# Centred router weights for the late token sums, adjacency products ahead of the logits, and sorted rows between the first two gathers in a fused graph-attention and mixture-of-experts kernel

## The chip, the cores and the metric

The kernel runs on one core of one Trainium2 chip. The metric is the device time of one execution in microseconds (us); lower is better. All times below are us unless ns is written.

## What is computed

The input `x` is 32 graphs of 256 nodes with 128 features, in fp32. Two layers follow, each fed by a layer norm of `x` and added back to it. The reference, cut to what matters here:

```python
x = x + gnn(layernorm(x), W_lin, W_val, a, W_out, adj, src, dst)    # 256 edges, 4 heads
x = x + ffn(layernorm(x), Wr, br, W1, b1, W2, b2, gamma, beta)      # 8 experts, best 2 per graph

# gnn: for every edge and head
e = einsum('behd,hd->beh', leaky_relu(Xq[:, src] + Xq[:, dst], 0.2), a) + log(adj[src, dst] + 1e-8)
attn = exp(e - segment_max(e, src)); attn = attn / segment_sum(attn, src)
Y = segment_sum(attn * Xv[:, dst], src) @ W_out.T

# ffn: one routing decision for a graph
logits = mean(x, axis=1) @ Wr + br          # mean over the 256 nodes of the normed rows
top2 of softmax(softmax(logits) * capacity scale), weights by a softmax of the two
out = layer_norm(sum over the 2 experts of w * (gelu(x @ W1 + b1) @ W2 + b2) + x, gamma, beta)
```

The routing of every graph needs the mean over all nodes of the second layer norm, and the capacity scale needs the routing of all 32 graphs. So no expert can start before the last graph has passed the first layer.

## The kernel before, in words

It is written engine by engine: `pe` (TensorE), `dve` (VectorE), `act` (ScalarE), `pool` (GpSimd) and `sp` (SyncE, DMA issues) each have one list of instructions in program order, and semaphores tie them together. No scheduler moves anything. Work goes in 16 pairs of graphs, n = 0 to 15 (`NP = 16`, `G = 2` graphs a pair, `T = 4` tiles of 128 rows a pair). An fp32 matmul stands in the trace as two passes, so the trace counts twice as many as the code; one with fp32r operands is a single pass. Four stages follow each other.

**Opening.** The edge lists are ranked by source node: `before`, `rank`, `place`, `placed` and `hot` are tables of 0 and 1 on DVE and POOL. Two small groups of matmuls into bank 5 (in the `pe` list, behind `turn(3, 1)`) sort the edges: `ones_r` times `placed` gives `sorted_row`, and `place` times `edges_col_r` gives `sorted_col`. `edges_col_r` and `ones_r` are rounded copies that DVE makes (L793, L794).

**Attention turns.** `turn(i, r)` of each engine handles pair i - lag. For one pair: DVE takes statistics and means (L305, L311). POOL computes -mean (L296), var + eps (L279), the power -1/2 (L281, called rstd) and shift = -mean times rstd (L299). Tile 0 of the pair is normed by DVE from mean and rstd (`first_tiles`, L317, `Z_DVE = 1`), tiles 1 to 3 by ACT from shift and rstd (`normed_rows`, L501). ACT rounds to `z_hi` (L507), DVE makes the remainder `z_lo` (`low_half`, L709). PE multiplies both with `gather` (8 passes of 512 columns), ACT copies the result to `edge_sb` (L514), PE applies `w_lin` (8 passes of 136 columns), DVE clips and weighs it (L739) and sums it by head into `raw_logits` (`head_sums`, L751). In the same turn PE makes half of a pair of values (`value_rows`, 4 passes into bank 6), and when both halves stand, ACT copies them (`copy_v`, L494), since bank 6 is used for the next.

**Softmax.** In the last turns the adjacency's entries are picked and turned (`adj_turned`), and ACT takes their logarithm (L559). PE transposes `raw_logits` into bank 5 and adds `log_adj` to it by a second matmul into the same columns. DVE and ACT alternate over the softmax (L864 to L877, L562 to L568). PE meanwhile makes the values of the pairs 7 to 12, which stand before the transposes of `attn` (L1307) in its list.

**Second half of the layer, routing, experts.** For every pair DVE weighs the values (L909), PE spreads and projects them (`gather_y`, `project`), DVE adds them to `x`, and the second layer norm is taken: POOL's four small instructions again, then u = x times rstd + shift on DVE and ACT, and for the last pairs ACT or POOL alone (`scaled`, L593, and L454). PE transposes u (`turned`, L1327), ACT copies the transposes and gets the sums over the nodes with them (`copy_u`, L584). For the last three pairs (`LAST = 3`) the sums do not wait for that: PE computes them in `sum_rows` as shift summed by `ones` plus x times rstd, into bank 7. `stay_warm(k, bank)` is k matmuls of 256 columns whose result nobody reads. The sums times `router_sb` are the logits of the routing; after a chain of some twenty small instructions ACT loads its table for gelu (L638) and picks the experts' weights (L644), and the expert stage begins on PE.

The lines that set the order around the change are, in `sum_rows` and in the `pe` list behind it:

```python
pe.wait_ge(shift2_ready, n + 1)          # sum_rows: 2 shift matmuls, then 4 of x by rstd
sum_rows(NP - 3)
turned(NP - 5)
stay_warm(2, banks[0])
sum_rows(NP - 2)
turned(NP - 4)
stay_warm(2, banks[0])
sum_rows(NP - 1).then_inc(usum_ready, 1)
```

## Time and profile before

| what | value |
|---|---|
| time, median of 3 runs | 262.47 |
| lowest and highest of the 3 | 255.21, 263.85 |
| the profiled execution's own time | 255.17 |
| its span, from first to last instruction | 253.1 |
| PE busy | 236.5 (93% of the span) |
| DVE, ACT, POOL busy | 198.3, 188.4, 149.3 |
| share of PE in the chain that ended last | 80% |
| granted TensorE clock, mean | 0.991 |

The own time is 2.07 above the span; that is what lies around the instructions. The span divides into the opening (0 to about 15), the attention turns (to 65), the softmax (to 75), the second half of the layer (to 124), the routing (to 138) and the experts (to the end). A busy share near 1 on PE says that PE's list sets the pace there; where PE is idle, the row behind the gap names what it waited for.

### The profile page before, as it was taken

Reading aid. Unit: us, or ns where it says so; the run is one execution under the profiler, and the core shown is the slowest. Engines: PE = TensorE matmul, PEld = TensorE weight load, DVE = VectorE, ACT = ScalarE, POOL = GpSimd, SP = SyncE. Lnnn points to the kernel's source line nnn. Section 1 sums busy time; section 2 is a strip of 40 time slices with the busy share of each in tenths; the row PEclk is TensorE's granted clock in tenths of the full one; section 3 lists DMA queues with packets and bytes.
Section 4 is the critical chain, followed back from the end, with each engine's and each line's share of the span. In section 5 each row is a group of like instructions: output and inputs, shape, how many; then the busy total and the mean of one; then the engine's idle time right before and its main releaser. Section 6 shows DMA issues by size and latency. Waiting matters only on the chain.

```text
span 253.1 us, 6284 instructions
## 1 busy us (share of the span) xinstructions
PE 236.5 (93%) x1739; PEld 222.1 (88%) x1740; DVE 198.3 (78%) x756; ACT 188.4 (74%) x452; POOL 149.3 (59%) x250
## 2 busy tenths in 40 slices
PE   6889999999899999999898999999999999999940
PEld 5778888889899999999886899999999999999940
DVE  3999999998662899999805248788888888888885
ACT  4589999998174257766868998888888888887310
POOL 5556555555000388787970247777777777777622
PEclk9999999999999999999999999999999999999996
DMA  4996000000000000000000161111111111111111
GB/s 140 353 352 281 1 0 3 0 0 4 0 0 4 0 0 3 0 1 4 0 0 3 37 256 44 44 41 41 41 41 41 41 41 39 37 35 40 38 62 43
DMA packets 10339, 13.38 MB, mean 53 GB/s; under 512 B 936, under 2 KB 9808, under 8 KB 9936
## 3 DMA queue, kind: packets, MB, share of 16 engines
q1 hardware_dynamic: 10320, 13.15, 15.0%
q8 instruction: 9, 0.15, 0.2%
q14 instruction: 10, 0.08, 0.1%
HBM read 8.93 MB, written 4.21 MB: 52 GB/s over the span
## 4 chain that ended last, share of the span: by engine, by line
PE 80%; DVE 10%; POOL 4%; issue 2%; DMA 1%; ACT 1%; DVEq 0%; SPq 0%; POOLq 0%
PE psum L1168 78%; POOL rstd L281 2%; PE psum L1327 2%; DMA edges_col_i<-in_edges_col 1%; DVE stats L305 1%; DVE stats L1059 1%; DVE psum L1047 1%; DVE part_sum L1047 1%; DVE psum L1071 1%; DVE x_sb L1079 1%; POOL u L480 0%; POOL x_sb L483 0%; DVE mean_var L311 0%; DVE mean_var L1065 0%; DVE u L756 0%
## 5 line engine op out<-in xcount | busy, mean ns | idle before, releaser
L1168 PE MATMUL psum<-w_sb,hT 128*128 x512 | 62.3, 275 | 0.1
L666 ACT ACTIVATE hT<-psum,b_sel 128x256 f32<-128x256 f32 x128 | 50.1, 473 | 14.6 <-PE psum L1168 13.5
L1168 PEld LDWEIGHTS psum<-w_sb,hT 128*128 128x128 f32 x512 | 59.9, 192 | 0.2 <-issue 0.2
L1168 PE MATMUL psum<-z_hi,w_sel 128*128 128x256 f32 x256 | 53.2, 291 | 0.0
L281 POOL TENSOR_TENSOR rstd<-var_eps,minus_half 128x4 f32<-128x4 f32 x46 | 48.2, 1049 | 3.6
L1168 PEld LDWEIGHTS psum<-z_hi,w_sel 128*128 128x128 f32 x256 | 41.6, 189 | 0.4 <-issue 0.3
L644 ACT CAST w_sel<-w_parts 128x512 fp32r x64 | 36.7, 635 | 0.0
L1168 PE MATMUL psum<-z_lo,w_sel 128*128 128x256 f32 x128 | 36.0, 281 | 0.0
L296 POOL TENSOR_TENSOR minus_mean<-mean_var,minus_one 128x4 f32<-128x4 f32 x32 | 6.4, 201 | 49.9 <-DVE mean_var L311 49.1
L427 POOL TENSOR_TENSOR z_lo<-edge_sb,z_hi 128x512 fp32r<-128x512 f32 x16 | 20.6, 1285 | 18.8 <-ACT z_hi L600 18.8
L1168 PE MATMUL psum<-spread,b_bc 128*128 128x256 f32 x128 | 30.4, 380 | 0.2 <-issue 0.2
L305 DVE BATCH_NORM_STATS2 stats<-x_sb 128x6 f32<-128x128 f32 (+1 forms) x128 | 27.4, 275 | 0.1
L483 POOL TENSOR_TENSOR x_sb<-x_sb,beta_sb 128x512 f32 (+1 forms) x16 | 20.5, 1284 | 11.3 <-DVE b_rows L1033 11.3
L1168 PE MATMUL psum<-w_sel,z_hi 128*128 128x512 f32 x64 | 26.6, 415 | 0.6 <-DVE z_lo L709 0.6
L1168 PEld LDWEIGHTS psum<-spread,b_bc 128*128 128x128 f32 x128 | 23.1, 190 | 2.8 <-issue 0.3
L1168 PE MATMUL psum<-w_sel,z_lo 128*128 128x512 f32 x64 | 25.2, 393 | 0.0
L1047 DVE SCALAR_TENSOR_TENSOR part_sum<-psum,weight_bc,u 128x256 f32<-128x256 f32 x32 | 15.4, 481 | 11.6 <-PE psum L1168 11.4
L1168 PEld LDWEIGHTS psum<-z_lo,w_sel 128*128 128x128 f32 x128 | 24.3, 190 | 0.0
L501 ACT ACTIVATE b_bc<-x_sb,shift,rstd 128x128 f32 (+1 forms) x48 | 20.3, 492 | 4.9 <-POOL shift L299 4.9
L1079 DVE SCALAR_TENSOR_TENSOR x_sb<-psum,rstd,x_sb 128x128 f32 (+1 forms) x64 | 18.2, 344 | 6.6 <-POOL rstd L281 5.0
L578 ACT COPY b_bc<-psum 128x512 f32<-128x512 f32 x16 | 9.4, 588 | 18.1 <-PE psum L1168 18.1
L1071 DVE SCALAR_TENSOR_TENSOR psum<-psum,mean_var,gamma_sb 128x128 f32<-128x128 f32 x64 | 19.7, 354 | 1.2
(170 smaller groups left out, 474.7 us busy)
## 6 DMA issues: line engine op xcount, KB each, us to landing
x_sb<-in_x SPq DMA_DIRECT2D x7, 512.0 KB, 8.7
out_y<-x_sb SPq DMA_DIRECT2D x14, 256.0 KB, 2.1
b_bc<-b_hbm SPq DMA_DIRECT2D x1, 1792.0 KB, 6.6
hT<-in_w SPq DMA_DIRECT2D x1, 1024.0 KB, 7.3
w_sb<-in_w SPq DMA_DIRECT2D x1, 1024.0 KB, 9.8
x_sb<-in_x SPq DMA_DIRECT2D x2, 256.0 KB, 3.8
out_y<-x_sb SPq DMA_DIRECT2D x4, 128.0 KB, 1.7
adj_sb<-in_adj SPq DMA_DIRECT2D x1, 256.0 KB, 4.8
```

Of the source, the lines that this page charges most:

```text
L281: nc.gpsimd.tensor_tensor(cut(rstd, s, T), cut(var_eps, s, T), minus_half[:, :], ALU.pow).then_inc(scale_ready, 1)
L305: last = nc.vector.bn_stats(cut(stats, s, T * 6, t * 6, 6), src[:, t * D:(t + 1) * D])
L427: nc.gpsimd.tensor_tensor(cut(uT_lo, s, G * N), cut(uT_sb, n, G * N), cut(uT_hi, s, G * N).bitcast(f32), ALU.subtract).then_inc(uT_lo_read ...
L483: nc.gpsimd.tensor_tensor(pair, pair, beta_sb[:].unsqueeze(1).to_broadcast([P, T, D]), ALU.add).then_inc(x_beta_ready, 1)
L501: last = nc.scalar.activation(cut(z, s * T + t, D), cut(x_sb, n, T * D, t * D, D), ACT.Identity, bias=cut(shift, s, T, t, 1), scale=cut(rs ...
L578: nc.scalar.copy(cut(yT, s, G * N), banks[s]).then_inc(y_copied, 1)
L644: last = nc.scalar.copy(cut(w1_sel, (s * G + g) * TOP + k, 2 * EW) .rearrange("p (h e) -> p h e", h=2), chosen)
L666: last = nc.scalar.activation(cut(hT, ((s * G + g) * TOP + k) * FC + c, N), banks[2 * g + k][:, c * N:(c + 1) * N], ACT.Gelu, bias=b1_sel[ ...
L1047: nc.vector.scalar_tensor_tensor(out=part if k == 0 else src, in0=src, scalar=cut(weight_bc, n, G * TOP, g * TOP + k, 1), in1=cut(u, n, T ...
L1071: last = nc.vector.scalar_tensor_tensor(out=summed(s, t), in0=summed(s, t), scalar=cut(mean_var, s, 2 * T, 2 * t, 1), in1=gamma_sb[:], op0 ...
L1079: return nc.vector.scalar_tensor_tensor(out=tile, in0=summed(s, t), scalar=cut(rstd, s, T, t, 1), in1=tile, op0=ALU.mult, op1=ALU.add)
L1168: return nc.tensor.matmul(out_, lhsT, rhs, start=start, stop=stop)
```

## The change

Seven edits in four places:

- **Opening.** `edges_col_r` and `ones_r` are made by POOL instead of DVE, ahead of its first turn. `placed` is made by DVE behind `first_tiles(1, 1)` instead of behind `low_half(1, 1)`. PE's sorting matmuls stand before `turn(3, 1)` instead of behind it, and the `stay_warm(1, ...)` there is gone. For the pairs 1 and 2 DVE norms two tiles and ACT two (`first_act`).
- **POOL's layer norm.** The product -mean stands behind the power instead of ahead of both, with a semaphore of its own, `minus_mean_ready`.
- **Softmax.** PE's last full turn leaves out its `value_rows` (second half of pair 6); they come behind the logits' products, and ACT's `copy_v` of pair 6 behind the logarithm. `log_adj`'s matmuls stand ahead of those of `raw_logits`. DVE sums pair 14 by head before it clips pair 15, graph by graph.
- **Router and late sums.** A new matmul of `ones` by `router_sb` and one DVE instruction give `router_centred` = router minus its mean over the features. The routing product uses it, so the late sums need no mean taken off: `sum_rows` loses its two shift matmuls and waits for rstd alone. The transposes of pair 12 stand ahead of the sums of pair 14, and of four `stay_warm` matmuls one is left. Two tiles of pair 13 go from ACT to POOL, ahead of the eight that POOL has.

The core of the diff:

```diff
+        def first_act(n):
+            return 2 * Z_DVE if isinstance(n, int) and 1 <= n < 3 else Z_DVE
...
             mean = cut(mean_var, s, 2 * T).rearrange("p (t k) -> p t k", k=2)[:, :, 0]
-            nc.gpsimd.tensor_tensor(cut(minus_mean, s, T), mean, minus_one[:, :], ALU.mult)
             layer_norm_scale(pool, n, s, done)
+            nc.gpsimd.tensor_tensor(cut(minus_mean, s, T), mean, minus_one[:, :],
+                                    ALU.mult).then_inc(minus_mean_ready, 1)
             pool.wait_ge(scale_ready, done + n + 1)
+            pool.wait_ge(minus_mean_ready, done + n + 1)
...
+            nc.gpsimd.tensor_copy(edges_col_r[:], edges_col_f[:]).then_inc(rounded_ready, 1)
+            nc.gpsimd.tensor_copy(ones_r[:], ones[:]).then_inc(rounded_ready, 1)
...
-            for n in range(NP - LAST + 1, NP):
+            for n in range(NP - LAST, NP):
                 pool.wait_ge(shift2_ready, n + 1)
-                for t in range(T):
+                for t in range(C if n == NP - LAST else 0, T):
...
-            turn(NP + 2, 0, NP // 2 - 2)
+            turn(NP + 2, 0)
             act.wait_ge(adj_turned, 1)
             nc.scalar.activation(log_adj[:], banks[7][:, 0:K], ACT.Ln, bias=log_eps[:]).then_inc(log_adj_ready, 1)
+            copy_v(V_EARLY - 2, V_BANK)
             copy_v(V_EARLY - 1, V_BANK)
...
-            scaled(NP - 3, slot(NP - 3), 0)
+            scaled(NP - 3, slot(NP - 3), 0, C)
...
-            dve.wait_ge(q_ready, NP)
+            head_sums(NP - 2, 0)
             dve.wait_ge(logits_ready, NP - 2)
-            clipped_rows(NP - 1, 1, 0)
-            head_sums(NP - 2, 0)
-            dve.wait_ge(q_ready, NP + 1)
-            clipped_rows(NP - 1, 1, 1)
             for g in range(G):
+                dve.wait_ge(q_ready, NP + g)
+                clipped_rows(NP - 1, 1, g)
                 graph_sums(NP - 1, 1, g)
...
+            dve.wait_ge(router_summed, 1)
+            nc.vector.scalar_tensor_tensor(out=router_centred[:], in0=banks[4][:, 0:X], scalar=-1.0 / D,
+                                           in1=router_sb[:], op0=ALU.mult, op1=ALU.add)
...
+            value_rows(V_EARLY - 2, G - 1, V_BANK)
             pe.wait_ge(v_copied, V_EARLY - 1)
             for g in range(G):
                 value_rows(V_EARLY - 1, g, V_BANK)
+            pe.wait_ge(params_in, PARAMS)
+            mm(banks[4][:, 0:X], ones[:], router_sb[:]).then_inc(router_summed, 1)
             late_values(0, V_SOFTMAX)
...
-                pe.wait_ge(shift2_ready, n + 1)
-                for c in range(C):
-                    mm(banks[7][:, at:at + G], ones[:],
-                       cut(shift, s, T).rearrange("p (g c) -> p c g", g=G)[:, c], c == 0, False)
+                pe.wait_ge(scale_ready, NP + n + 1)
...
             turned(NP - 5)
-            stay_warm(2, banks[0])
+            turned(NP - 4)
             sum_rows(NP - 2)
-            turned(NP - 4)
-            stay_warm(2, banks[0])
+            stay_warm(1, banks[0])
             sum_rows(NP - 1).then_inc(usum_ready, 1)
-            mm(banks[6][0:B, 0:X], usum[:], router_sb[:]).then_inc(routing_products, 1)
+            mm(banks[6][0:B, 0:X], usum[:], router_centred[:]).then_inc(routing_products, 1)
```

How the instructions stand, at two places. First PE's list around the softmax. `w_sel` is the memory that `place` lies in, `attn` that of `raw_logits`, and `nets_sb,edge_sb` are value rows. Before:

```order
L1168 MATMUL psum<-u,edge_sb 128x136 x4
L1168 MATMUL psum<-adj_edge,w_sel 128x1 x4
L1168 MATMUL psum<-ident,attn 128x128
L1168 MATMUL psum<-ident,log_adj 128x128
L1168 MATMUL psum<-ident,attn 128x128
L1168 MATMUL psum<-ident,log_adj 128x128
L1168 MATMUL psum<-nets_sb,edge_sb 128x128 x24
L1307 MATMUL psum<-ident,attn 128x128 x2
```

And in the changed kernel:

```order
L1178 MATMUL psum<-u,edge_sb 128x136 x4
L1178 MATMUL psum<-adj_edge,w_sel 128x1 x4
L1178 MATMUL psum<-ident,log_adj 128x128 x2
L1178 MATMUL psum<-ident,attn 128x128 x2
L1178 MATMUL psum<-nets_sb,edge_sb 128x128 x6
L1178 MATMUL psum<-router_sb,ones 128x8
L1178 MATMUL psum<-nets_sb,edge_sb 128x128 x20
L1323 MATMUL psum<-ident,attn 128x128 x2
```

What moved: the two `log_adj` matmuls come first; two value matmuls more stand behind the logits (the second half of pair 6), the router's product stands between the values of pair 7 and the rest, and the last full turn has two value matmuls less.

Second, PE's list from the last projections of the layer to the router's product. `ident,u` is `turned` and `rstd,x_sb` is `sum_rows`. Before:

```order
L1168 MATMUL psum<-nets_sb,b_bc 128x128 x8
L1327 MATMUL psum<-ident,u 128x128 x8
L1168 MATMUL psum<-shift,ones 128x2 x2
L1168 MATMUL psum<-rstd,x_sb 128x1 x4
L1327 MATMUL psum<-ident,u 128x128 x4
L1168 MATMUL psum<-count_row,ones 128x256 x2
L1168 MATMUL psum<-shift,ones 128x2 x2
L1168 MATMUL psum<-rstd,x_sb 128x1 x4
L1327 MATMUL psum<-ident,u 128x128 x4
L1168 MATMUL psum<-count_row,ones 128x256 x2
L1168 MATMUL psum<-shift,ones 128x2 x2
L1168 MATMUL psum<-rstd,x_sb 128x1 x4
```

And in the changed kernel:

```order
L1178 MATMUL psum<-nets_sb,b_bc 128x128 x8
L1343 MATMUL psum<-ident,u 128x128 x8
L1178 MATMUL psum<-rstd,x_sb 128x1 x4
L1343 MATMUL psum<-ident,u 128x128 x8
L1178 MATMUL psum<-rstd,x_sb 128x1 x4
L1178 MATMUL psum<-count_row,ones 128x256
L1178 MATMUL psum<-rstd,x_sb 128x1 x4
L1178 MATMUL psum<-router_centred,usum 32x8
L1343 MATMUL psum<-ident,u 128x128 x4
```

What moved: the shift matmuls are gone, the transposes of pair 12 stand right behind those of pair 11, and one keep-warm matmul is left of four.

## Rows read from the trace of the kernel before

**Rows 1.** The chain of work that ended last: start, us, what. Its longest piece.

```profile
141.67 91.68 PE psum L1168 x794
```

**Rows 2.** Timeline of DVE, opening: start, us, engine, line, operation, out<-in, [idle before <-releaser].

```profile
12.44 0.35 DVE L317 TENSOR_SCALAR b_bc<-x_sb,mean_var,rstd 128x128 f32<-128x128 f32 x1 [0.28 <-POOL rstd L281]
...
14.67 0.69 DVE L709 TENSOR_TENSOR z_lo<-b_bc,z_hi 128x512 fp32r<-128x512 f32 x1 [0.32 <-ACT z_hi L507]
...
15.49 0.73 DVE L796 TENSOR_SCALAR w_sel<-count_row,rank,edges_col_f 128x256 fp32r<-128x256 f32 x2
...
18.52 0.69 DVE L709 TENSOR_TENSOR z_lo<-b_bc,z_hi 128x512 fp32r<-128x512 f32 x1
```

**Rows 3.** Timeline of PE, opening.

```profile
15.46 0.47 PE L1168 MATMUL psum<-w_sel,z_hi 128*128 128x512 f32 x1 [0.63 <-DVE z_lo L709]
...
18.68 0.48 PE L1168 MATMUL psum<-w_sel,ones_r 128*128 128x256 f32 x2
...
19.36 0.48 PE L1168 MATMUL psum<-w_sel,z_hi 128*128 128x512 f32 x1
```

**Rows 4.** Timeline of PE, from the last full turn to the transposes of attn.

```profile
61.06 0.61 PE L1168 MATMUL psum<-nets_sb,edge_sb 128*128 128x128 f32 x4
61.42 0.47 PE L1168 MATMUL psum<-w_sel,z_hi 128*128 128x512 f32 x1
...
67.14 0.46 PE L1168 MATMUL psum<-ident,attn 128*128 128x128 f32 x2 [0.51 <-DVE attn L845]
...
68.11 5.57 PE L1168 MATMUL psum<-nets_sb,edge_sb 128*128 128x128 f32 x48
73.52 0.41 PE L1307 MATMUL psum<-ident,attn 128*128 128x128 f32 x2
```

**Rows 5.** Timeline of ACT, the same stretch.

```profile
61.70 0.59 ACT L494 COPY edge_sb<-psum 128x512 f32<-128x512 f32 x1 [0.61 <-PE psum L1168]
...
66.67 0.26 ACT L559 ACTIVATE log_adj<-psum,log_eps 128x2 f32<-128x2 f32 x1 [1.61 <-PE psum L1168]
...
73.02 0.42 ACT L568 ACTIVATE attn<-seg_sum 128x256 f32<-128x256 f32 x1 [0.49 <-DVE seg_sum L877]
```

**Rows 6.** Timeline of DVE: the last head sums.

```profile
66.28 0.77 DVE L845 TENSOR_REDUCE attn<-u 128x8 f32<-128x272 f32 x2
```

**Rows 7.** Timeline of POOL: layer norm of pair 13, and its eight tiles.

```profile
122.72 0.20 POOL L296 TENSOR_TENSOR minus_mean<-mean_var,minus_one 128x4 f32<-128x4 f32 x1
...
123.15 1.01 POOL L281 TENSOR_TENSOR rstd<-var_eps,minus_half 128x4 f32<-128x4 f32 x1
...
127.76 3.48 POOL L454 TENSOR_SCALAR u<-x_sb,rstd,shift 128x128 f32<-128x128 f32 x8
```

**Rows 8.** Timeline of PE, the late sums and the last transposes.

```profile
124.58 0.58 PE L1168 MATMUL psum<-shift,ones 128*128 128x2 f32 x4 [0.80 <-POOL shift L299]
125.02 1.03 PE L1168 MATMUL psum<-rstd,x_sb 128*128 128x1 f32 x8
...
126.39 1.03 PE L1168 MATMUL psum<-count_row,ones 128*128 128x256 f32 x4
...
130.21 1.03 PE L1168 MATMUL psum<-rstd,x_sb 128*128 128x1 f32 x8
...
133.31 1.09 PE L1327 MATMUL psum<-ident,u 128*128 128x128 f32 x8
```

**Rows 9.** Timeline of ACT: end of pair 10's copy, and the gelu table.

```profile
126.27 0.20 ACT L584 ACTIVATION_READ_ACCUMULATOR edge_sb<-psum 128x1 f32 x1
...
135.27 1.28 ACT L638 ACT_TABLE_LOAD   x1
```

**Rows 10.** The page's granted clock of TensorE in 40 slices (tenths).

```profile
PEclk9999999999999999999999999999999999999996
```

**Rows 11.** Windows: stretch, us, busy (count) of PE, PEld, DVE, ACT, POOL; PEclk, DMA, GB/s.

```profile
248.00:249.00 1.00, 0.00 (x0) 0.00 (x0) 0.93 (x6) 0.00 (x0) 0.00 (x0) 0.79 0.00 0
```

**Rows 12.** Keep-warm passes at the start: min/median/max ns, first and last start.

```profile
L1168 PE MATMUL psum<-count_row,ones x6: 634/634/796, 2.4 to 4.7; 128*128 128x256 f32 x6
```

More of the change, by code:

```diff
@@ L1248, in _ @@
             last.then_inc(sorted_ready, 1)
-            for i in range(4, NP + 1):
+            pe.wait_ge(nets_in, 32)
+            turn(3, 1)
+            for i in range(4, NP):
                 turn(i, i % 2)
```

60 lines of the change are left out of this document (30 added, 30 removed).

## The prediction

> **What bounds the kernel now.** I read the chain of waits first: its longest piece is 91.68 of the expert stage, all PE [rows 1]. The change leaves that stage alone; it can only start it earlier or later. So I read backwards: what starts it, and where is PE idle before it? The timelines of PE show few gaps. One stands in the opening, where PE waits 0.63 for z_lo at 15.46 [rows 3]. One stands ahead of the logits' transposes, 0.51 at 67.14 [rows 4]. One stands ahead of the late sums, 0.80 at 124.58, with POOL's shift as releaser [rows 8]. Behind it runs a serial chain (sums, routing, table load at 135.27 [rows 9]) in which every engine is short of work. In the softmax, PE is not idle where it seems to have time: 48 passes of value rows run from 68.11 without a break to the transposes of attn at 73.52, and ACT has attn ready at 73.02 + 0.42 = 73.44 [rows 4, 5]. The two are level, so a pass added to PE between them moves the end by its own length.
>
> **Opening.** DVE is the engine that decides when the second gather starts (z_lo of pair 1 at 14.67, which had waited 0.32 for ACT) [rows 2]. Ahead of that z_lo the change puts one more tile, 0.27 to 0.35, and the two `placed` tables, 0.65 to 0.73 [rows 2]; it takes off about 0.15, because rstd comes earlier by one POOL product of 0.20 less its overlap [rows 7], which shortens the 0.28 of waiting at 12.44 [rows 2]. ACT is done earlier (two tiles instead of three), so the 0.32 of idle is eaten first: 0.27 + 0.65 - 0.15 - 0.32 = 0.45. PE starts its second gather at 15.91 instead of 15.46 [rows 3]. The sorting products, 19.36 - 18.68 = 0.68 [rows 3], now lie in the gap ahead of it, so the third gather could start at 18.68 + 0.45 = 19.13 instead of 19.36. It needs z_lo of pair 2. That stood at 18.52 [rows 2], and DVE, which loses its casts but has a second extra tile there, brings it only some 0.1 earlier. I take -0.1. Ends: -0.68 if the sorting leaves the path whole, +0.45 if the later start is never made up. No row shows the two casts on POOL; between a POOL product of 0.20 and a tile of 0.44 each [rows 7] they fit or nearly fit ahead of its first turn, and both ends hold them. The keep-warm matmul taken out there filled waiting.
>
> **Softmax.** Leaving out half a pair's value rows brings PE's last gather earlier by at most 61.42 - 61.06 = 0.36 [rows 4]; z_lo allows 0.33. All behind moves with it. The logarithm, ready at 66.93 [rows 5], is then ready at 66.60. The logits, which PE had waited for, come earlier still: beside the 0.33, one of the two head sums in 0.77 [rows 6] is done before the last graph's clipping. So the logarithm is now last, PE starts at 66.65 instead of 67.14, and putting its products first gains nothing by itself. That is -0.49.
>
> Then comes the moved half pair, and it brings a new wait. It writes bank 6, and pair 7's values go to the same bank, so PE must stand until ACT has copied pair 6. The row of before has this sequence with other work on PE beside it: 4 passes from 61.06, ACT's copy from 61.70 for 0.59 [rows 4, 5]. With some 0.05 back to PE that is 0.64 + 0.59 + 0.05 = 1.28 from the first of these passes to the first of pair 7, and nothing in PE's list may pass. The router's product behind pair 7 is two passes at 5.41 / 48 = 0.11 [rows 4], 0.22. The rest of the list is as before. Sum: -0.49 + 1.28 + 0.22 = +1.0 at the transposes of attn, 74.5 instead of 73.5. The softmax itself is not late: its start moves by -0.49, and the copy of pair 7 ahead of exp on ACT costs back some 0.8, so attn is ready near 73.8, still ahead of PE. Ends: +0.2 if the hand-over costs no more than its 4 passes (-0.49 + 0.45 + 0.22), +1.5 if the head start of 0.49 is lost as well. The one new DVE instruction lies in its waits for ACT; no row shows it, at 0.77 for two head sums of more elements [rows 6] it is 0 to 0.4, and 0 here. From 75 to 124 PE is the pace again, so I keep the +1.0 until the late sums.
>
> **Late sums and routing** (times of before, without that +1.0). POOL's rstd of pair 13 ends at 123.15 + 1.01 = 124.16 [rows 7]. The product ahead of it is gone (-0.15), while the longer hand-over of the two pairs before it gives back 0.1; PE starts at 124.2 instead of 124.58 [rows 8]. The three shift sums, 125.02 - 124.58 = 0.44 each [rows 8], are gone. Sums of pair 13 take 0.9 (1.03 less overlap), pair 11's transposes 0.45: 125.6. Pair 12's transposes reuse the bank that ACT copies for pair 10 until 126.47 [rows 9]: a new wait of 0.9, so 126.55 to 127.0. Sums of pair 14 to 127.9, one keep-warm matmul of 0.43 (half of the 4 passes at 126.39 [rows 8]) to 128.35, sums of pair 15 to 128.35 + 1.03 = 129.38, against 130.21 + 1.03 = 131.24 [rows 8]. The sums are earlier by 1.86.
>
> What is late next? POOL. It had 8 tiles in 3.48 from 127.76 [rows 7], 0.435 each. It now has 10, begins 0.2 later (its layer norms hand over 0.05 slower each), and ends at 127.98 + 4.35 = 132.33. PE's last four transposes need the last tile. Before, they were the second half of the eight at 133.31 [rows 8], so at 133.75, and the table load followed at 135.27 [rows 9], 1.52 later. Now 132.43 + 1.52 = 133.95. The gain of the sums is cut from 1.86 to 1.3; with ACT free for that copy at once I take 1.35. Ends: 0.7, if the tiles take 0.48 each beside DVE's work and start 0.2 later still; 1.86, if the last transposes are hidden.
>
> **Sum.** -0.1 + 1.0 - 1.35 = -0.45. The profiled execution took 255.17 in a span of 253.1, so I expect a span near 252.65 and an own time near 254.7. Its own time stands at the low end of the runs shown (255.21), 7.3 below their median. No row tells where the others lose it, so I carry the difference over: 262.47 - 0.45 = 262.0.
>
> **What the clock could do.** The granted clock is at full level in all slices but the last [rows 10]; it falls at 248, where PE has nothing left to do [rows 11]. No gap inside the kernel, up to the 0.80 at 124.58 [rows 8], was followed by a fall. The Trainium skill (TensorE: Matmul & The Clock Gate, Part 1) says that the chip lowers the clock to half when TensorE has been little used and raises it only after sustained work. By that rule this change, which takes keep-warm work out and adds gaps of 0.8 and 0.9, speaks against itself, and it is the last rival below.
>
> **Rivals.**
> 1. The routing gain arrives whole and the hand-over is partly covered. For it: ACT is idle behind the logarithm, so the copy starts at once. Against it: PE's list is strictly ordered, and POOL's last tile is a plain sum of rows. Time: -0.1 + 0.5 - 1.86 = -1.5, or 261.0.
> 2. Slower than before: POOL decides the routing. Place: the last transposes at 132.4. Price: each 0.1 that POOL ends later is 0.1 of the table load. With 0.7 of gain instead of 1.35 the sum is +0.2, and 0.3 with an opening that gains nothing, so 262.8. It decides from an end of POOL's tiles past 132.8. For it: POOL's power takes 1.01 in one row and its small product 0.20 [rows 7], it has no idle time between, and two tiles more stand ahead. Against it: in the row of before the eight tiles ran beside an idle DVE, as they will now.
> 3. The clock falls in the routing. Passes of 256 columns start 0.43 apart at the start of the kernel (634 ns each [rows 12]) and 0.22 apart later [rows 8], so half speed costs as much again. That start has the printed clock at full level, so this print alone does not prove the contrary. Passes on the path from 126.5 to the experts are about 3 to 4, and the first 3 of the experts would run slow as well, half of that in work: +3.5 on the forecast, 265.5, also slower than before.
>
> **How the numbers follow.** Forecast 0.55, rival 1 0.17, rival 2 0.20, rival 3 0.08. The likeliest case alone spans -1.7 to +0.8, the ends of its terms not all falling together. A measurement of this kernel can tell about 2%, 5.2, from no change, and the first three cases lie within 1.5 of none. But the runs of one kernel spread over 8.6. The range must hold a median at either end of that spread: 255.17 - 2.0 = 253.2 below, 263.85 + 0.75 = 264.6 above. Faster by over 2%: 0.05, only if the runs fall otherwise. Slower: 0.07, most of rival 3. Within: 0.88.
>
> **What would show it.** Right, if PE has a gap of 0.8 between two groups of value rows near 68 with ACT's copy as releaser, if the transposes of attn start 0.9 to 1.1 later, if PE waits some 0.9 for ACT ahead of pair 12's transposes, if the sums end 1.9 earlier relative to that, and if PE waits for POOL's tiles ahead of its last transposes. Wrong, if the transposes of attn are not later than 73.7, if POOL's ten tiles are done before PE asks, if the second gather starts by 15.5, or if the granted clock falls anywhere before the last slice.

## The result, and the profile after

| | before | changed |
|---|---|---|
| executions run beside each other | 255.21, 255.60, 262.47, 263.85 | 258.27, 258.95, 259.25, 260.24 |
| median | 259.04 | 259.1 |
| profiled execution: own time, span | 255.17, 253.1 | 259.25, 257.5 |
| mean granted clock of it | 0.991 | 0.969 |
| PE, DVE, ACT, POOL busy | 236.5, 198.3, 188.4, 149.3 | 239.4, 199.2, 187.2, 155.2 |

The ratio of changed to before is 1.014, with an interval of 1.0096 to 1.0185; it leaves out the two slow executions of before, above 262, which alone make the two medians of the table agree. So the changed kernel is slower than before by some 3.6. That is within 2%, as forecast, but the forecast was -0.45.

The span of the profiled execution is 4.4 longer. Each row below is the start of one instruction that both timelines have, and the last column is what was lost or won since the row above.

| where | before | changed | later by | since the row above |
|---|---|---|---|---|
| DVE's first instruction | 4.30 | 4.76 | 0.46 | +0.46 |
| fourth gather | 22.75 | 23.69 | 0.94 | +0.48 |
| projections of the last full turn | 60.13 | 61.89 | 1.76 | +0.82 |
| first product of the logits' transposes | 67.14 | 68.42 | 1.28 | -0.48 |
| transposes of attn | 73.52 | 76.35 | 2.83 | +1.55 |
| router's product | 131.59 | 132.44 | 0.85 | -1.98 |
| gelu's table load | 135.27 | 137.52 | 2.25 | +1.40 |
| first product of the experts | 137.81 | 141.04 | 3.23 | +0.98 |
| their longest piece in the chain | 141.67 | 145.63 | 3.96 | +0.73 |

The first row is not the change: DVE starts when the edge lists have landed. In the other profiled executions of the study it starts at 4.25 to 4.43, and once at 4.77, with both openings among them.

The page of the changed kernel, its second part: PE's busy tenths in 40 slices, and the granted clock.

```profile
PE   6789999999899999999989999999999999999950
...
PEclk9999999999999999999975999999999999999995
```

The line of before has no digit under 9 ahead of its last slice [rows 10]. Here two slices in the middle, each 6.4 long, show 7 and 5. The prediction had named this among the signs of its being wrong. The windows say where (us of busy time and count for PE, PEld, DVE, ACT, POOL, then the clock):

```profile
129.00:131.00 2.00, 1.68 (x14) 1.65 (x15) 0.00 (x0) 1.98 (x11) 1.78 (x6) 1.00 0.00 0
131.00:132.00 1.00, 1.00 (x10) 0.97 (x8) 0.00 (x0) 0.62 (x2) 1.00 (x3) 1.00 0.00 0
132.00:133.00 1.00, 0.65 (x5) 0.57 (x6) 0.34 (x3) 0.00 (x0) 1.00 (x4) 0.57 0.00 0
133.00:136.00 3.00, 3.00 (x14) 2.32 (x13) 1.43 (x10) 1.11 (x4) 2.18 (x6) 0.50 0.00 0
136.00:138.00 2.00, 2.00 (x10) 1.40 (x8) 1.36 (x10) 1.71 (x5) 0.00 (x0) 0.50 0.00 0
138.00:141.00 3.00, 3.00 (x10) 2.12 (x9) 1.11 (x7) 2.99 (x7) 0.00 (x0) 0.50 0.00 0
141.00:142.00 1.00, 1.00 (x5) 0.91 (x4) 0.00 (x0) 1.00 (x3) 0.00 (x0) 0.50 0.07 16
142.00:143.00 1.00, 1.00 (x9) 1.00 (x8) 0.00 (x0) 0.12 (x1) 0.00 (x0) 0.81 0.00 0
```

The clock is at its upper level (2.4 GHz) until 132.2, at the lower (1.2 GHz) for ten microseconds, and up again once the experts' products run. Note that PE shows as fully busy at the lower level: its passes are simply longer, so a busy share of 1 does not say that all is well. PE's timeline over the late sums and the routing (start, us, engine, line, operation, out<-in, [idle before <-releaser]):

```profile
127.00 1.02 PE L1178 MATMUL psum<-rstd,x_sb 128*128 128x1 f32 x8 [0.41 <-POOL rstd L287]
...
129.32 0.66 PE L1343 MATMUL psum<-ident,u 128*128 128x128 f32 x4 [0.81 <-ACT edge_sb L595]
129.82 0.95 PE L1178 MATMUL psum<-rstd,x_sb 128*128 128x1 f32 x8
...
131.14 0.95 PE L1178 MATMUL psum<-rstd,x_sb 128*128 128x1 f32 x8
132.44 0.24 PE L1178 MATMUL psum<-router_centred,usum 128*32 128x8 f32 x2 [0.35 <-DVE usum L959]
132.62 1.12 PE L1343 MATMUL psum<-ident,u 128*128 128x128 f32 x4
...
134.72 1.97 PE L1343 MATMUL psum<-ident,u 128*128 128x128 f32 x8
...
139.53 2.08 PE L1178 MATMUL psum<-count_row,ones 128*128 128x256 f32 x4
141.04 0.78 PE L1178 MATMUL psum<-z_hi,w_sel 128*128 128x256 f32 x1
```

Up to the router's product this is what was forecast: PE released by rstd instead of shift, a wait of 0.81 for ACT ahead of pair 12's transposes, all sums earlier. From there every pass of PE is slow until 142. The eight transposes take 1.97, before 1.09 [rows 8], and the four keep-warm passes ahead of the experts 2.08. In the timeline of before these four, at 136.78, took 1.13.

PE's timeline around the softmax, and ACT's:

```profile
69.38 0.61 PE L1178 MATMUL psum<-nets_sb,edge_sb 128*128 128x128 f32 x4
70.67 1.16 PE L1178 MATMUL psum<-nets_sb,edge_sb 128*128 128x128 f32 x8 [0.68 <-ACT edge_sb L504]
71.66 0.29 PE L1178 MATMUL psum<-router_sb,ones 128*128 128x8 f32 x2
...
76.35 0.38 PE L1323 MATMUL psum<-ident,attn 128*128 128x128 f32 x2
```

```profile
70.03 0.59 ACT L504 COPY edge_sb<-psum 128x512 f32<-128x512 f32 x1 [1.71 <-PE psum L1178]
...
75.27 0.42 ACT L579 ACTIVATE attn<-seg_sum 128x256 f32<-128x256 f32 x1 [0.49 <-DVE seg_sum L887]
```

From the first passes into bank 6 to those of pair 7 it is 70.67 - 69.38 = 1.29. ACT has attn ready at 75.69, and PE turns it at 76.35: PE is the later one, as forecast.

What was not forecast lies in the attention turns. The timelines of POOL and of DVE in one of them:

```profile
49.28 0.73 POOL L303 TENSOR_TENSOR minus_mean<-mean_var,minus_one 128x4 f32<-128x4 f32 x1
50.15 0.20 POOL L307 TENSOR_TENSOR shift<-minus_mean,rstd 128x4 f32<-128x4 f32 x1
```

```profile
49.26 0.69 DVE L720 TENSOR_TENSOR z_lo<-b_bc,z_hi 128x512 fp32r<-128x512 f32 x1
```

The small product -mean, which now stands behind the power, falls into DVE's z_lo and ends 0.06 behind it. The view of one tile gives minimum, median and maximum of its 32 instructions in ns, first for the changed kernel, then for before:

```profile
L303 POOL TENSOR_TENSOR minus_mean<-mean_var,minus_one x32: 194/202/1036, 9.3 to 130.3; 128x4 f32<-128x4 f32 x32
L307 POOL TENSOR_TENSOR shift<-minus_mean,rstd x32: 199/201/467, 9.7 to 130.7; 128x4 f32<-128x4 f32 x32
```

```profile
L296 POOL TENSOR_TENSOR minus_mean<-mean_var,minus_one x32: 197/201/203, 7.5 to 126.1; 128x4 f32<-128x4 f32 x32
L299 POOL TENSOR_TENSOR shift<-minus_mean,rstd x32: 200/204/765, 9.1 to 127.6; 128x4 f32<-128x4 f32 x32
```

In six of the turns the product takes 0.70 to 0.75, and shift comes only behind it, 0.40 behind the end of z_lo here. In before it is shift itself that stands beside z_lo, at 0.43 to 0.44 in most turns, and it ends 0.06 behind z_lo. The largest numbers of both views, 1036 and 765, are from the turn at 22, where DVE has a second instruction with two inputs (`same`) just ahead of z_lo in the changed kernel's timeline and in that of before.

From one pair's projections to the next is 3.22 in before, eleven times from 24.71 on. Here it is 3.20 to 3.23 eight times and 3.54, 3.54 and 3.47 in between, 0.85 more in all.

### The profile page after: what moved, and what is told of

Its sections match the earlier page's. It is cut to its first block, busy times and chain, and to the rows that moved or that the text cites. A ratio compares the mean times of both kernels' runs of the same rounds, so it can differ in the third digit from the quotient of the medians.

```text
span 257.5 us, 6283 instructions
## 1 busy us (share of the span) xinstructions
PE 239.4 (93%) x1721; PEld 223.8 (87%) x1722; DVE 199.2 (77%) x757; ACT 187.2 (73%) x448; POOL 155.2 (60%) x254
## 4 chain that ended last, share of the span: by engine, by line
PE 82%; DVE 8%; POOL 3%; ACT 2%; issue 2%; DMA 1%; SPq 0%; POOLq 0%; DVEq 0%
PE psum L1178 79%; PE psum L1343 3%; DMA edges_col_i<-in_edges_col 1%; POOL rstd L287 1%; DVE stats L313 1%; DVE stats L1069 1%; DVE psum L1057 1%; DVE part_sum L1057 1%; DVE x_sb L1089 1%; ACT edge_sb L595 1%; DVE psum L1081 1%; ACT u L604 1%; POOL u L490 0%; POOL x_sb L493 0%; POOL var_eps L285 0%
## 5 line engine op out<-in xcount | busy, mean ns | idle before, releaser
L1178 PE MATMUL psum<-z_hi,w_sel 128*128 128x256 f32 x256 | 54.4, 296 | 0.0
L287 POOL TENSOR_TENSOR rstd<-var_eps,minus_half 128x4 f32<-128x4 f32 x46 | 49.2, 1069 | 3.6
L1178 PEld LDWEIGHTS psum<-z_hi,w_sel 128*128 128x128 f32 x256 | 42.6, 194 | 0.2
L285 POOL TENSOR_TENSOR var_eps<-mean_var,ln_eps 128x4 f32<-128x4 f32 x46 | 9.8, 213 | 50.9 <-DVE mean_var L319 44.5
L511 ACT ACTIVATE b_bc<-x_sb,shift,rstd 128x128 f32 (+1 forms) x46 | 19.5, 489 | 7.1 <-POOL shift L307 7.1
## 6 DMA issues: line engine op xcount, KB each, us to landing
out_y<-x_sb SPq DMA_DIRECT2D x14, 256.0 KB, 2.1
x_sb<-in_x SPq DMA_DIRECT2D x2, 256.0 KB, 4.1
adj_sb<-in_adj SPq DMA_DIRECT2D x1, 256.0 KB, 5.2
```

Source lines behind the costliest of these rows:

```text
L285: nc.gpsimd.tensor_tensor(cut(var_eps, s, T), var, ln_eps[:, :], ALU.add).then_inc(var_eps_ready, 1)
L287: nc.gpsimd.tensor_tensor(cut(rstd, s, T), cut(var_eps, s, T), minus_half[:, :], ALU.pow).then_inc(scale_ready, 1)
L511: last = nc.scalar.activation(cut(z, s * T + t, D), cut(x_sb, n, T * D, t * D, D), ACT.Identity, bias=cut(shift, s, T, t, 1), scale=cut(rs ...
L1178: return nc.tensor.matmul(out_, lhsT, rhs, start=start, stop=stop)
```

## The experiments

Two questions: what made the clock fall, and where the rest went. Theory A says that the keep-warm matmuls taken out (three of four in the late sums) let it fall. The other suspects were the hand-over through bank 6 in the softmax, POOL's order (theory C) and the opening. Eleven kernels ran, each beside runs of before on the same chip. The mean clock of an execution tells how much of it ran at the lower level: the three profiled executions without a fall have 0.988 to 0.991, those with one 0.956 to 0.984.

**The changed kernel with keep-warm work put back.**

```diff
             turned(NP - 5)
+            stay_warm(2, banks[0])
             turned(NP - 4)
             sum_rows(NP - 2)
-            stay_warm(1, banks[0])
+            stay_warm(2, banks[0])
```

> The changed kernel with four keep-warm matmuls again (two ahead of pair 12's transposes, two ahead of pair 15's sums) instead of one. Theory A (the clock falls to half at 132 because the keep-warm work is gone): the granted clock stays at 1.00 through the routing, the sums end no earlier than now (the first two lie in a wait of 0.81, the others cost 0.45), and the first expert matmul starts about 2.5 to 3 earlier: time 256.0 to 256.9 where the changed kernel has 259. Theory B (the clock falls because of the new gaps at 69.9 and 77.6, or by chance): still half clock in the routing, time 259 or 0.4 more.

Measured: 256.51, 257.58, 261.46 and 261.81; the profiled one has a span of 255.8 and a mean clock of 0.984. Its windows:

```profile
136.00:138.00 2.00, 1.83 (x11) 1.20 (x11) 1.16 (x8) 1.97 (x5) 0.00 (x0) 1.00 0.00 0
138.00:139.00 1.00, 1.00 (x5) 0.73 (x3) 0.22 (x3) 1.00 (x4) 0.00 (x0) 0.59 0.00 0
139.00:141.00 2.00, 2.00 (x10) 2.00 (x10) 0.64 (x5) 1.90 (x4) 0.00 (x0) 0.50 0.04 8
141.00:142.00 1.00, 1.00 (x8) 1.00 (x8) 0.00 (x0) 0.16 (x1) 0.00 (x0) 0.70 0.00 0
```

The fall comes six microseconds later and lasts three instead of ten. That speaks for A in part: three more matmuls helped, but did not hold the clock. The two executions above 261, with mean clocks of 0.962 and 0.968, say that worse falls still occur. POOL's ten tiles, with the routing at full clock, can be read here too, in the timelines of PE and POOL:

```profile
134.12 1.35 PE L1343 MATMUL psum<-ident,u 128*128 128x128 f32 x8
130.42 4.33 POOL L464 TENSOR_SCALAR u<-x_sb,rstd,shift 128x128 f32<-128x128 f32 x10
```

The tiles end at 134.75, after PE has begun its last transposes, and these take 1.35 instead of 1.09 [rows 8]: PE waits for the last tile, as forecast. From the router's product to the table load it took 136.30 - 132.29 = 4.01, before 135.27 - 131.59 = 3.68 [rows 9].

**The changed kernel with POOL's order as before.**

```diff
+            nc.gpsimd.tensor_tensor(cut(minus_mean, s, T), mean, minus_one[:, :], ALU.mult)
             layer_norm_scale(pool, n, s, done)
-            nc.gpsimd.tensor_tensor(cut(minus_mean, s, T), mean, minus_one[:, :],
-                                    ALU.mult).then_inc(minus_mean_ready, 1)
             pool.wait_ge(scale_ready, done + n + 1)
-            pool.wait_ge(minus_mean_ready, done + n + 1)
```

> The changed kernel with POOL's product -mean ahead of the power again. Theory C (behind the power this product falls into DVE's two-input z_lo and is held up, then shift comes 0.14 later still, so ACT and z_lo lose their slack): shift ends within 0.1 of the end of DVE's z_lo instead of 0.4 behind it, the three turns of 3.5 become 3.22, and the last full turn's gather starts 0.8 earlier against the start of DVE's first instruction; rstd comes 0.15 later, so the late sums start 0.4 later. If the clock still falls, time about 0.4 to 0.6 below the changed kernel. Rival D (the loop is slower because the opening left DVE and ACT out of step): no change in the turns, time the same or 0.3 more.

Measured: 258.09 to 259.15 in four executions, ratio 1.0111 (0.9992 to 1.0231). Every turn is 3.22 again, and the transposes of attn stand at 75.16 instead of 76.35 (0.49 of that is the earlier start of DVE, so 0.70 is the edit's). The 0.4 to 0.6 expected of the time did not come: the clock now falls at 129.2 and again at 146.2, and the median is 259.03.

**The changed kernel with the values of pair 6 back in the last full turn.**

```diff
-            turn(NP, 0, False)
+            turn(NP, 0)
...
-            value_rows(V_EARLY - 2, G - 1, V_BANK)
...
-            copy_v(V_EARLY - 2, V_BANK)
```

> The changed kernel with the half pair of values in the last full turn again and its copy on ACT there. Theory E (the new hand-over through bank 6 costs PE 0.83 and is on the path): no gap of PE behind the logits' products, transposes of attn 0.9 earlier against the last full turn's gather (1.28 less, 0.36 more ahead). Time 0.9 less, if the clock behaves as in the changed kernel. Rival (the softmax chain hides the gap): transposes not earlier by more than 0.3. If the granted clock stays full here, the gap at 69.9 has a part in the fall.

Measured: 260.29 to 262.16, ratio 1.02 (1.007 to 1.033), so slower than the whole change. Its timeline of PE has no gap where pair 7 begins:

```profile
69.16 1.06 PE L1177 MATMUL psum<-nets_sb,edge_sb 128*128 128x128 f32 x8
70.05 0.29 PE L1177 MATMUL psum<-router_sb,ones 128*128 128x8 f32 x2
70.19 4.71 PE L1177 MATMUL psum<-nets_sb,edge_sb 128*128 128x128 f32 x40
74.74 0.38 PE L1321 MATMUL psum<-ident,attn 128*128 128x128 f32 x2
```

The hand-over is gone: from the logits' transposes to those of attn it takes 74.74 - 68.19 = 6.55, with it 76.35 - 68.42 = 7.93. The saving is real, 0.7 net at that point (74.74 against 75.45 in the first run, which has the same opening and DVE start). Yet the end is later, and the windows say why:

```profile
127.00:128.00 1.00, 0.28 (x2) 0.28 (x3) 0.11 (x2) 1.00 (x7) 0.78 (x4) 0.93 0.00 0
128.00:129.00 1.00, 1.00 (x7) 1.00 (x6) 0.00 (x0) 0.62 (x4) 0.90 (x2) 0.50 0.00 0
129.00:135.00 6.00, 5.65 (x24) 4.96 (x24) 0.84 (x5) 2.29 (x9) 4.49 (x11) 0.50 0.00 0
135.00:142.00 7.00, 7.00 (x26) 5.28 (x25) 3.40 (x22) 5.19 (x12) 0.00 (x0) 0.50 0.01 2
142.00:144.00 2.00, 2.00 (x10) 1.91 (x10) 0.00 (x0) 0.82 (x2) 0.00 (x0) 0.50 0.00 0
```

The clock fell at 127.8, right behind the wait of 0.81 for ACT ahead of pair 12's transposes, which here ends at 127.72, and stayed down for some 17. This is the trap of judging an edit by the total: a part that is worth -0.7 came out at +1.8 against the whole change (medians 260.86 and 259.1) because the moment of the fall moved.

**The changed kernel with the opening as before.**

```diff
-            return 2 * Z_DVE if isinstance(n, int) and 1 <= n < 3 else Z_DVE
+            return Z_DVE
...
-            nc.gpsimd.tensor_copy(edges_col_r[:], edges_col_f[:]).then_inc(rounded_ready, 1)
-            nc.gpsimd.tensor_copy(ones_r[:], ones[:]).then_inc(rounded_ready, 1)
```

(and the sorting matmuls and `placed` where before has them)

> The changed kernel with the opening as before (casts and placed tables on DVE behind z_lo of pair 1, sorting behind the second turn, one tile of pairs 1 and 2 on DVE). Theory F (the new opening costs 0.4 at the third gather, because z_lo of pairs 1 and 2 wait for DVE and POOL): the third gather starts 0.3 to 0.5 earlier against DVE's first instruction, time 0.3 to 0.5 less. Rival (the 0.46 by which the edge lists landed later in the changed kernel's profile is all of it): third gather within 0.1, time the same.

Measured: 257.41 to 263.57 in ten executions, median 259.68, ratio 1.0097 (1.0038 to 1.0156). The second, third and fourth gather start at 15.63, 19.50 and 22.79. With the changed opening and DVE starting at the same time (the first run above) they start at 15.79, 19.73 and 23.22. So the opening cost 0.2 to 0.4 at these gathers; it did not gain. Nothing of that is left at the transposes of attn, at 75.42 here and 75.45 in the first run: the eleven turns, which have POOL's new order in both, lose 0.73 here and 0.40 there. The expected 0.3 to 0.5 less of time can't be read from executions that spread over 6.

**Before, with only -mean behind the power.** The edit of POOL's order made on the kernel before, the reverse of the diff above.

> The kernel before with one edit: POOL's product -mean stands behind the power. Theory C (it falls into DVE's two-input z_lo, so shift ends some 0.3 to 0.4 later and ACT and z_lo lose their slack): some of the turns between 23 and 62 take 3.3 to 3.5 instead of 3.22, the last full turn starts 0.5 to 0.9 later, and no other stage changes: time 0.5 to 1.0 more at an undisturbed clock, about 256. Rival D (the product is free behind the power, the loss in the changed kernel came from its opening): all turns 3.22, time 255.2.

Measured: lowest 255.77, five of ten at 255.8 to 256.0, the others up to 265.43, ratio 1.0042 (0.9999 to 1.0085). The lengths of three turns are 3.51, 3.47 and 3.44, the transposes of attn start at 74.29 instead of 73.52, and the profiled clock does not fall. So theory C holds: the edit alone costs 0.8 at that point, with the clock at its upper level throughout, though the interval of the times just takes in no change.

**Before, with less keep-warm work.**

```diff
             turn(2, 0)
-            stay_warm(1, banks[4])
...
             turned(NP - 5)
-            stay_warm(2, banks[0])
             sum_rows(NP - 2)
             turned(NP - 4)
-            stay_warm(2, banks[0])
+            stay_warm(1, banks[0])
```

> The kernel before with one keep-warm matmul ahead of the sums of pair 15 instead of four behind pairs 11 and 12 (and none in the opening). The three matmuls removed there are 1.3 of PE time. Theory A (their loss lets the clock fall): granted clock at half somewhere between 128 and 142 in every run, time 257 to 260 in spite of the shorter list. Theory B (the new gaps of the changed kernel make it fall): clock as in the kernel before, full in the better runs, and the lowest time about 254 (1.3 less work on PE, less what ACT's copy of pair 10 holds back).

Measured: 257.50, 257.63, 259.18 and 259.67, ratio 1.0113 (1.0005 to 1.022). Its windows:

```profile
126.00:128.00 2.00, 2.00 (x20) 2.00 (x19) 0.00 (x0) 1.22 (x7) 1.84 (x6) 1.00 0.00 0
128.00:129.00 1.00, 1.00 (x7) 0.86 (x5) 0.00 (x0) 0.78 (x5) 1.00 (x4) 0.60 0.00 0
129.00:131.00 2.00, 2.00 (x11) 2.00 (x11) 0.00 (x0) 1.59 (x5) 2.00 (x5) 0.50 0.00 0
```

and a row of PE's timeline and the longest piece of the chain:

```profile
129.41 1.85 PE L1168 MATMUL psum<-rstd,x_sb 128*128 128x1 f32 x8
142.74 93.27 PE psum L1168 x794
```

This is the cleanest of the tests. Nothing else of the change is in it, PE has less to do, and the clock falls at 128.2 all the same. The sums of pair 15 take 1.85 instead of 1.03 [rows 8]. The chain's longest piece begins 1.07 later and is 93.27 long instead of 91.68 [rows 1], because the clock falls once more at 145.2, among the first experts. Since the clock of before falls in some executions too, the four have to be told from those. Their mean clocks are 0.965 to 0.971, and those of the changed kernel 0.969 to 0.974. None of the 68 executions of before beside the eleven kernels has one between 0.959 and 0.975. Theory A holds for the kernel before as well.

**The changed kernel with more keep-warm work than it had before.** The diff of the first run, and:

```diff
             turned(NP - 6)
+            stay_warm(1, banks[0])
...
             turned(NP - 3)
-            stay_warm(1, banks[0])
+            stay_warm(2, banks[0])
...
             turned(NP - 1)
+            stay_warm(1, banks[0])
```

> The changed kernel with keep-warm matmuls in every wait of PE around the routing: one ahead of the sums of pair 13, two ahead of pair 12's transposes, two ahead of the sums of pair 15, two instead of one ahead of the product of the probabilities, one behind the last transposes. Some 0.5 to 0.9 of them is on the path. Theory A (TensorE is too little used between 126 and 137): full clock up to the experts in the profiled run, time 255.5 to 256.5, and the spread over the runs below 1.5. Rival (the fall comes at a time that the kernel's work does not set): clock falls in some runs as in e1, spread of several us.

Measured: 256.40 to 259.38 in ten executions, median 258.23, ratio 1.0109 (1.0065 to 1.0153). None is above 259.4, but the expected 255.5 to 256.5 and the spread below 1.5 were missed. The profiled one has full clock through the whole routing; it falls only at 144.8. So keep-warm work held the clock in the routing of this execution. The chain's longest piece is 93.58 from 142.81. It starts 1.14 later than before [rows 1], which is DVE's start (0.13), opening, turns and softmax less the gain of the late sums, and loses another 1.90 in the piece itself, at the lower clock. Eight of the ten have mean clocks of 0.976 to 0.983. The two at 0.987 and 0.988 took 256.40 and 256.54, against 254.79 to 255.46 for before at clocks of 0.988 or more: without a fall, as far as the mean clock tells, this kernel is still some 1.3 slower than before. Some 0.4 of that is the added work: from the transposes of attn to the router's product it takes 56.52, the changed kernel 56.09.

**The late part alone.** The kernel of the run before, with opening, POOL's order and the values of pair 6 as before. Of the change it keeps the centred router, the late sums, the two tiles on POOL and the order of products and sums around the logits.

> The changed kernel with opening, POOL's order and the values of pair 6 as before, and with the keep-warm matmuls of the run above: only the centred router, the late sums, the two tiles on POOL and the order of products around the logits are left of the change. By the terms measured so far (opening 0.4, turns 0.8, hand-over 0.9 saved, sums 1.9 earlier less 0.5 of keep-warm and 0.5 for POOL's tiles) it takes 253.8 to 254.5 if the clock stays full, against 255.2 of the kernel before. If the clock falls as in the changed kernel: 257.

Measured: 253.73 to 257.11 in ten executions, median 255.49, ratio 0.9967 (0.9914 to 1.002), although in the profiled one DVE started at 4.77. The transposes of attn stand at 74.01, 0.02 from before once that start is taken off. The clock is full through the routing and falls at 142.6. The two executions with mean clocks of 0.987 and 0.988 took 253.73 and 253.90, within the 253.8 to 254.5 expected of a full clock or just under it; the other eight, at 0.976 to 0.983, took 255.3 to 257.1.

**Before, with more keep-warm work.** The second diff of keep-warm work above, on the kernel before.

> The kernel before with more keep-warm work only: one more such matmul ahead of the sums of pair 13, two instead of one ahead of the product of the probabilities, one behind the last transposes. Theory A (a clock that falls in some executions is what spreads the runs of the kernel before, and the stretch from 124 to 138 is where it falls): the executions at 256.8 to 264 become rarer, the profile shows full clock up to the experts, and the fast ones stay at 255.2, since the added passes lie in waits (at most +0.3). Rival R (the spread is nothing that PE's occupation in the routing decides): as many executions over 256.5 as before, about one in three. A second rival: the added passes are themselves on the path, 0.2 each, and the fast executions move to 255.8.

Measured in twelve executions: 254.55 to 256.96, ratio 1.0018 (0.9983 to 1.0053). Of the 30 executions of before on the same chip 11 are between 261.9 and 264.6, with mean clocks of 0.943 to 0.958; here there is none, and no clock is under 0.982. So the large losses went with three more keep-warm matmuls, as theory A has it. That their falls lay in the routing is argued: no trace of an execution of before above 256 was kept. The table load stands at 135.18, as before (135.27), so the added passes cost nothing in the routing. But seven of the twelve are at 256.2 to 257.0, against two of the 30 of before between 256 and 258, and the profiled one falls at 143.4, among the first experts. With a fall of any size it is 7 of 12 against 13 of 30: the work made the loss small, not rare, and the median rose from 255.22 to 256.27.

**The late part alone, with one more keep-warm matmul in the experts' first wait.**

```diff
                                     ident[0:B, 0:B]).then_inc(routing_products, 1)
+                stay_warm(1, banks[4])
                 pe.wait_ge(routing_steps, RT_MIXED)
```

> As the run with the late part only (centred router, late sums, tiles on POOL and the order of the products left; keep-warm work added), and one more keep-warm matmul in the wait of the mixing product behind the experts' first hidden rows, where PE was busy for 0.63 of a microsecond and the granted clock fell 1.5 later. Theory A: with that wait filled, the clock stays at full level past 143, the chain's longest piece is 91.7 again instead of 93.58, and the own times gather near 253.7 (the late part's gain of some 1.0 to 1.5 is then seen against 255.3). Rival: the fall at 142.8 is caused by what lies further back (the waits of the routing) or by nothing on PE; then the piece stays at 93.6 in most executions and the median near 255.5.

Measured: 253.94 to 257.77 in twelve, median 254.94, ratio 0.9992 (0.9946 to 1.0037). The profiled span is 252.5, with a clock that stays up until the end of PE's work. The table load is at 133.78 against 135.18 in the run beside it: -1.40. Half of the executions gather at 254.1, not at the expected 253.7; the other half still lose 1.5 to 3.7. The ratio tells no difference from before.

**The same, with eight tiles on POOL.**

```diff
-            for n in range(NP - LAST, NP):
+            for n in range(NP - LAST + 1, NP):
                 pool.wait_ge(shift2_ready, n + 1)
-                for t in range(C if n == NP - LAST else 0, T):
+                for t in range(T):
...
-            scaled(NP - 3, slot(NP - 3), 0, C)
+            scaled(NP - 3, slot(NP - 3), 0)
```

> As the run beside it, but ACT norms all four tiles of pair 13 and POOL has eight tiles instead of ten. Theory P of the prediction (POOL's last tile sets the last transposes and the table load): POOL ends 0.85 earlier, the table load comes 0.4 to 0.6 earlier than in the run beside it, and the time falls by as much. Rival: with the keep-warm work in PE's list the last transposes (132.3 there) are level with the tiles' end (132.5), so nothing moves by more than 0.15; and ACT, with 0.8 more work ahead of the exponentials of the routing, may be late: then up to +0.5.

Measured: 253.87 to 256.97 in eleven, median 254.05, ratio 0.9969 (0.9938 to 0.9999). The tiles end 0.84 earlier and nothing follows from it. The timeline of POOL, then PE's:

```profile
127.73 3.45 POOL L460 TENSOR_SCALAR u<-x_sb,rstd,shift 128x128 f32<-128x128 f32 x8
```

```profile
131.80 1.09 PE L1339 MATMUL psum<-ident,u 128*128 128x128 f32 x8
```

With ten tiles the last eight transposes start at 131.82 and the table load at 133.78; with eight at 131.80 and 133.76. The rival holds in this version: the added keep-warm work makes PE late enough for either. This is the version with the lowest median, 1.2 below that of before (255.22). Its ratio is barely below 1, and part of its lead in the mean (254.48 against 258.24 for the 30 of before) is that it has no execution above 257.

A pair to keep in mind: the last two kernels have PE's instructions at the same times within 0.03 up to 142. In the profiled execution of the second the clock fell at 142.5 (0.74 in 142 to 143, then 0.50), in that of the first it did not.

## Why the prediction was wrong

The softmax and the late sums were sized well. The sign was wrong for three reasons: the clock, which was a rival with a chance of 0.08 (some 2.8), POOL's order in the turns, priced at nothing (0.82), and the opening (0.58 more than forecast). The clock is the largest and not the only one. Taken from the rows, the change without it is +0.48 + 0.82 + 1.07 - 1.98 + 0.33 = +0.72, an estimate that has the sign of the result, not of the forecast. The median of 259.1 lies within the range given, but that range was made as wide as the spread of before, so this says little.

**The clock (rival 3).** The step that failed is the one from [rows 10] to "No gap inside the kernel, up to the 0.80 at 124.58 [rows 8], was followed by a fall". That was true of one execution, with four keep-warm matmuls in it, and the change takes three of them out. The prediction named the rule of the Trainium skill (TensorE: Matmul & The Clock Gate, Part 1) that spoke against the change, and it computed +3.5 for rival 3. The trace agrees with the rule's direction: with the work gone the granted clock fell to 0.50. In the profiled execution the routing gave back 1.40 + 0.98 + 0.73 = 3.1 from the router's product to the experts. Some 0.3 of that is POOL's, by the first run, so the clock took about 2.8, an estimate. The forecast and this rival together give 258.2 on the own time of 254.7; 259.25 was measured. Taking only the keep-warm work out of before shows the cause: +2.7 in the span, of which 1.07 is lost up to the experts and 1.59 in them. Putting more in kept the clock up through the routing in the profiled executions. The price was well sized and its chance was not: nothing in the trace priced the removed keep-warm work.

**The median.** "No row tells where the others lose it, so I carry the difference over" was the second failed step: 262.0 was forecast and 259.1 measured. The 7.3 between the profiled execution and the median of three only says which executions were met. Of 30 executions of before 11 are at 261.9 to 264.6, with mean clocks of 0.943 to 0.958, and none of the 12 executions with more keep-warm work in its routing is. So the mechanism is a fall of the clock here too; where it fell in them no trace shows. The changed kernel lost in another way, by about the same amount in all four executions (mean clocks 0.969 to 0.974), so the offset did not carry over. Some of its variants have large losses as well (263.57 at 0.950 with the opening as before).

**Opening: -0.1 forecast, +0.48 measured**, just past the upper end given for it (+0.45). The second gather came as computed (+0.36 net of DVE's start, 0.45 forecast). The failed step is z_lo of pair 2, which was to come "only some 0.1 earlier" and came 0.48 later net of that start (19.46 against 18.52 [rows 2]). The extra tile and the two `placed` tables stand on DVE ahead of the statistics of pair 2 too, and that the sum left out. The means of pair 2 stand at 15.41 instead of 14.19, 0.76 later net of the start. POOL's shift ends at 17.87 instead of 16.54, 0.87 later, and ACT, which waited 1.91 for it, wins back 0.39 with its one tile less: +0.48. POOL also runs into z_lo of pair 1 there, but it did so in before as well, and at the same price, first before and then changed:

```profile
14.69 1.57 POOL L281 TENSOR_TENSOR rstd<-var_eps,minus_half 128x4 f32<-128x4 f32 x1
15.49 0.75 POOL L285 TENSOR_TENSOR var_eps<-mean_var,ln_eps 128x4 f32<-128x4 f32 x1 [2.25 <-DVE mean_var L319]
```

The power takes 1.57 instead of 1.01 in the one, var_eps 0.75 instead of 0.20 in the other. Put back alone, the opening gave 0.2 to 0.4 at the gathers.

**POOL's order: nothing forecast for the turns, +0.82 measured**, and 0.8 again on before alone (0.40 in the profile of the first run, which has the same order). The failed step is that the swap was priced by the sum of POOL's instructions, which does not change, and not by what lies beside them on DVE. In before the instruction that falls into z_lo is shift itself, 0.43 in most turns; now it is in six turns the product ahead of it, 0.70 to 0.75, and shift comes behind. Why this lengthens only three of the eleven turns was not followed up. The Trainium skill (GPSIMD Engine Reference, Key points) says that POOL shares its ports to memory with DVE and collides with those DVE instructions that have two inputs from memory. The trace agrees: z_lo has two such inputs, and the small product ended 0.06 behind it.

**Softmax: +1.0 forecast, +1.07 measured** (-0.48 and +1.55; -0.49, +1.28 and +0.22 were the terms). The hand-over took 1.29, with the wait of 0.68 for ACT's copy that was foretold as 0.8, and the run without it removes the gap.

**Late sums: -1.86 forecast, -1.98 measured**, with both waits at their places. The cut to -1.35 by POOL's ten tiles was partly right. In the first run they cost 0.33 (4.01 against 3.68), where 0.5 was reckoned. In the changed kernel itself the tiles end at 130.84 + 4.34 = 135.18, and PE, at half clock, comes to its last four transposes later than that (near 135.6, at 0.22 a pass), so the sign "PE waits for POOL's tiles" fails there for a reason that has nothing to do with POOL. With POOL's order as before and more keep-warm work ten tiles cost nothing and eight bring nothing. The whole late part is then worth -1.40 at the table load.

**Open.** Why the clock falls among the first experts in some executions and not in others was not settled. Mean clocks of 0.983 or less stand in 8 of 10 executions with the late part alone, in 6 of 12 with one more keep-warm matmul, and in 2 of 11 with eight tiles besides, and the last two have PE's instructions at the same times.

## What to carry to other kernels

Treat work that exists to keep the clock up as a part of the kernel with a price of its own: taking it out is an edit by itself, tried on the kernel before, and here it cost more (2.8) than the rest of the late part gained (1.98). Look at the granted clock before the totals, because an edit that is worth -0.7 can read as +1.8 when the fall moves. When the executions of one kernel spread over 9, compare their mean clocks before you carry a median over. A small instruction of POOL can last as long as what DVE does beside it, so swapping two of them on a chain is not free though their sum is the same. And an instruction that is put ahead of one wait is ahead of everything behind it on that engine: here two tables that fitted ahead of one z_lo made the statistics of the next pair late.

## What the runs showed of the hardware

- In the changed kernel PE waited 0.41 and 0.81 and was busy for 1.52 of 2.00 in 127 to 129 and for 1.68 in 129 to 131, and the granted clock fell from 1.00 to 0.50 at 132.2, for ten microseconds; in other runs it was down for 3 to 17. In the kernel before with less keep-warm work the last wait of PE before the fall at 128.2 ended at 124.49, and PE was busy for 2.00 of 2.00 in 126 to 128. The profiled execution of before has the same wait of 0.80 at 124.58 and no fall. So no single gap decides it, and a busy share of 1 just ahead of it does not exclude it.
- The first passes of the experts start 0.21 apart at the lower level and 0.12 at the upper in the changed kernel's trace.
- A POOL product of 128x4 takes 0.20 alone, 0.70 to 0.75 where z_lo on DVE, with two inputs from memory, starts beside it, and 1.04 where two such DVE instructions follow each other. At 49.28 it ended 0.06 behind z_lo.
